# Second attention: a second level of pairwise sums on GpSimd

### Which function is being tuned?

```python
def _L1_attn_ref(x, Wq, Wk, Wv, Wo, Kq, Kk):
    B, L, D_MODEL, H, HD, FD = (1, 256, 256, 16, 64, 64)
    EPS = 1e-12
    ...
    def _feature_map(t, K):
        f = jnp.einsum('hdf,bhld->bhlf', K, t)
        feats = jnp.concatenate([jax.nn.softmax(f, axis=-1), jax.nn.softmax(-f, axis=-1)], axis=-1)
        return jnp.maximum(feats, EPS)
    q = _heads(x @ Wq)
    k = _heads(x @ Wk)
    v = _heads(x @ Wv)
    qf = _feature_map(q, Kq)
    kf = _feature_map(k, Kk)
    kv = jnp.cumsum(kf[:, :, :, None, :] * v[..., None], axis=2)
    o = jnp.einsum('bhlf,bhldf->bhld', qf, kv)
    z = jnp.einsum('bhlf,bhlf->bhl', qf, jnp.cumsum(kf, axis=2)) + EPS
    o = o / z[..., None]
    y = o.transpose(0, 2, 1, 3).reshape(x.shape[0], x.shape[1], H * HD)
    return y @ Wo
```

### What does the change do?

After the first pairwise sum, GpSimd adds the two halves of its result once more, into a new buffer of 16 columns for each group; it waits for its own first sum in between. VectorE's row sum reads that buffer, 512 columns in place of 1024.

```diff
+        quarter = sb("quarter", [P, 2, 2 * H1, F1 // 4])
...
             def folds(a, j):
 
-                s, half = a.b * 2 + j, F1 // 2
+                s, half, part = a.b * 2 + j, F1 // 2, F1 // 4
                 pool.wait_ge(S["exp_ready"], a.t * 2 + j + 1)
                 wait(pool, S["rec_ready"], a.t * 2 + j - 1)
                 f = feat[:, s, :, :, :].rearrange("p h s f -> p (h s) f")
-                pool.tensor_tensor(out=fold[:, j, :, :], in0=f[:, :, 0:half], in1=f[:, :, half:F1], op=ALU.add).then_inc(S["folded"], 1)
+                pool.tensor_tensor(out=fold[:, j, :, :], in0=f[:, :, 0:half], in1=f[:, :, half:F1], op=ALU.add).then_inc(S["half_folded"], 1)
+                pool.wait_ge(S["half_folded"], a.t * 2 + j + 1)
+                pool.tensor_tensor(out=quarter[:, j, :, :], in0=fold[:, j, :, 0:part], in1=fold[:, j, :, part:half],
+                                   op=ALU.add).then_inc(S["folded"], 1)
...
-                chain.done(dve.tensor_reduce(out=fsum[:, s, :], in_=fold[:, j, :, :], axis=AX, op=ALU.add))
+                chain.done(dve.tensor_reduce(out=fsum[:, s, :], in_=quarter[:, j, :, :], axis=AX, op=ALU.add))
```

More of the change, by code:

```diff
@@ L1592, in stage_attention1 @@
         names = ("xn_ready f_ps f_read ext_ready shift_ready exp_ready rec_ready mul_ready feat_ready v_ready "
-                 "t_ps t_read x_read x_low folded s_ps s_ready o_ps o_read y_ready w_ps h_ready steps").split()
+                 "t_ps t_read x_read x_low half_folded folded s_ps s_ready o_ps o_read y_ready w_ps h_ready steps").split()
         S = {n: K.sem("b_" + n) for n in names}
```

### What did one profiled run look like?

How to read it: one execution, slowest core, us unless ns; L and a number is a source line. 1 busy time by engine, 2 the same in 40 slices (tenths; PEclk the granted TensorE clock), 3 DMA queues, 4 the chain that set the end, 5 groups by cost and what they waited for, 6 DMA issues and landing times. The chain is left out here.

```text
span 1690.2 us, 28938 instructions
## 1 busy us (share of the span) xinstructions
PE 1460.3 (86%) x9639; PEld 1163.9 (69%) x9639; DVE 1131.1 (67%) x2363; ACT 746.4 (44%) x1351; POOL 765.8 (45%) x424
## 2 busy tenths in 40 slices
PE   3998898979998887765889888888768999999997
PEld 2887777879997554442667666676756677777775
DVE  7999992766664369885877877777536354444445
ACT  3666665511111236562434334343243366666661
POOL 0000000233331039983545354544242769999980
PEclk9999999989997798977999999999958999999999
DMA  4233330000000212437000000000011355565534
GB/s 202 105 145 149 131 130 0 0 1 1 0 0 18 86 42 100 139 84 146 1 1 1 0 0 0 0 0 1 0 52 40 137 217 196 208 225 205 194 137 162
DMA packets 53475, 137.59 MB, mean 81 GB/s; under 512 B 13568, under 2 KB 38496, under 8 KB 47264
## 3 DMA queue, kind: packets, MB, share of 16 engines
q1 hardware_dynamic: 49664, 126.45, 21.7%
q0 software_dynamic: 3744, 10.29, 1.7%
HBM read 118.15 MB, written 18.58 MB: 81 GB/s over the span
## 5 line engine op out<-in xcount | busy, mean ns | idle before, releaser
L2143 PE MATMUL g_u<-g_xg,w_b 128*128 128x256 bf16 x1518 | 172.5, 275 | 1.2 <-POOL w_b L1233 1.2
L1639 POOL TENSOR_TENSOR b_fold<-b_feat 128x1024 f32<-128x1024 f32 x32 | 75.1, 2347 | 215.0 <-ACT b_feat L1679 215.0
L2143 PEld LDWEIGHTS g_u<-g_xg,w_b 128*128 128x128 bf16 x1518 | 147.9, 99 | 22.2 <-POOL w_b L1233 1.4
L2155 PE MATMUL g_d<-w_b,g_hb 128*128 128x256 bf16 x1116 | 162.5, 275 | 0.0
L447 PE MATMUL ps_mean<-x,diag 128*128 128x256 f32 x512 | 119.7, 394 | 45.7 <-ACT diag L406 45.7
L2319 DVE TENSOR_TENSOR g_hf<-g_silu,g_u 128x256 f32<-128x256 f32 x186 | 75.8, 420 | 119.3 <-ACT g_silu L2260 119.0
L1753 PE MATMUL b_ps_f<-wb,b_xb 128*128 128x512 bf16 x576 | 140.2, 391 | 12.6 <-POOL b_xb L1651 10.3
L447 PEld LDWEIGHTS ps_mean<-x,diag 128*128 128x128 f32 x512 | 99.8, 197 | 64.9 <-ACT diag L406 45.9
L2155 PEld LDWEIGHTS g_d<-w_b,g_hb 128*128 128x128 bf16 x1116 | 94.5, 97 | 64.4 <-issue 39.1
L1395 POOL TENSOR_TENSOR h<-h,e_rnd 128x512 f32<-128x512 f32 x64 | 133.3, 2118 | 8.2 <-ACT e_rnd L1451 8.0
L1233 POOL TENSOR_TENSOR w_b<-w_f,w_b 128x2816 bf16<-128x2816 f32 x24 | 132.7, 5528 | 5.5 <-ACT w_b L1218 5.5
(11 more groups left out here) (258 smaller groups left out, 3368.6 us busy)
## 6 DMA issues: line engine op xcount, KB each, us to landing
w_f<-in_f_up SPq DMA_DIRECT2D x24, 1408.0 KB
x<-in_x SPq DMA_DIRECT2D x16, 2048.0 KB, 7.7
w_f<-in_f_down SPq DMA_DIRECT2D x24, 640.0 KB
e_grow<-gates SPq DMA_DIRECT2D x8, 1024.0 KB, 4.7
g_xr<-slots SPq DMA_DIRECT2D x23, 260.0 KB, 6.9
slots<-zero SPq DMA_DIRECT2D x1, 5888.0 KB, 23.1
w_f<-expert_outputs SPq DMA_DIRECT2D x8, 512.0 KB, 8.2
e_wu_f<-in_f_up SPq DMA_DIRECT2D x8, 352.0 KB, 5.3
```

What stands on the lines that cost most here:

```text
L1639: pool.tensor_tensor(out=fold[:, j, :, :], in0=f[:, :, 0:half], in1=f[:, :, half:F1], op=ALU.add).then_inc(S["folded"], 1)
L2143: last = pe.matmul(ps_u[bank][:, half * SB:(half + 1) * SB], wb[:, slot, wh, w0:w0 + P], x(xh, kc), start=(i == 0), stop=(i == len(parts) ...
L2155: last = pe.matmul(ps_d[n.b][:, a * D:(a + 1) * D], hb[0:w, n.b, hh, c, a * P:(a + 1) * P], wb[0:w, slot, wh, w0:w0 + D], start=(i == 0), ...
```

### How long did it take before?

| what | us |
|---|---|
| median of 3 runs | 1688.79 (1688.7 to 1692.04) |
| the profiled execution's own time | 1691.95 |
| its span in the trace | 1690.2 |
| busy: TensorE / VectorE / GpSimd / ScalarE | 1460.3 / 1131.1 / 765.8 / 746.4 |
| first and last start of the fold on GpSimd | 781.5 and 1189.2 |

### Faster or slower?

Change in run time: +1.3%.

With the change the kernel takes 1712.38 us (median of 4 runs, 1711.5 to 1715.4), against 1690.01 us (1688.7 to 1692.04) for the kernel before, run beside it: ratio 1.0131, 95% interval 1.0113 to 1.0149. It is slower by 22 us. The profiled execution took 1711.5 us, with a span of 1709.7 us.

What follows compares the result with a forecast made beforehand. It took a loop through VectorE, ScalarE and GpSimd to bound the second attention, 16 tiles of 27.05 us; one added GpSimd sum per tile lies on it: 16 x 1.3 = 21 us, 1688.8 + 21 = 1709.5 us, range 1704 to 1715.

Steps and rivals of the forecast that it cites:

- VectorE's wait for the second scaling: Second attention, VectorE's last loop instruction: 1.77 us, 30.6 us in all, once per tile; puts GpSimd's four instructions on the loop.
- 4.2 us of idle time: GpSimd, after the first pair sum of each tile: the sum added there falls into this idle time.
- halving the row sums: VectorE, two row sums per tile, 1.21 us each: perhaps 0.6 us saved twice, off the loop, so buys nothing.
- The rival: VectorE's own order sets the step: 2 x 0.6 us off each of 16 tiles, about 1670 us; faster given 0.05.
- 1.25 us for the added sum: GpSimd, after the second pair sum, ahead of both scalings: 512 columns written, estimated between 0.68 us for 256 and 2.35 for 1024.
- the wait on GpSimd's own result: GpSimd, before the sum added after the second pair sum: 0.05 to 0.1 us, once per tile.
- this term: GpSimd's sum added after the second pair sum, with its wait: 16 x 1.3 = 21 us.

### Why was the prediction right?

The main cause, outright: a step of this attention is a loop through VectorE, ScalarE and GpSimd, and one of the two added GpSimd sums, the keys', lies on it, 16 times, 1.36 us each. With that sum alone the kernel took 1711.58 us, as with the whole change (1712.38); with the other added sum alone it took 1693.03 us, and the kernel before 1691.04 us beside them.

*What sets the step.* The prediction took VectorE's wait for the second scaling, 1.77 us in every inner tile, as the sign that GpSimd's run of instructions (the keys' pair sum, a scaling, the low part of the next tokens, a second scaling) is on the loop. That held: the wait is 1.77 to 1.87 us in the inner tiles both before and after, whether GpSimd's part of a step, from the keys' pair sum to VectorE's second bound (its maximum with 1e-12 over the keys' features), is 11.15 or 12.51 us, so whatever is added to that part moves VectorE's next tile by as much. (It read 16 such waits as one per tile. Fifteen are for the second scaling; one, 1.97 us, is for the first tile's first scaling, and the last tile has none. Nothing hangs on it.) The link from VectorE to ScalarE stands in the timeline of all engines of the kernel before, 1000 to 1030 us; the next pair sum for the keys started at 1027.43 us, right behind this exponential:

```profile
1024.19 1.21 DVE L1873 TENSOR_TENSOR b_feat<-b_ext,b_ps_f 128x1024 f32<-128x1024 f32 x1
1025.43 1.91 ACT L1679 ACTIVATE b_feat<-b_feat 128x2048 f32<-128x2048 f32 x1 [0.92 <-DVE b_feat L1873]
```

*The sums for the queries.* It said that the sum added after the first pair sum falls into 4.2 us of idle time. It did: the idle time went from 4.30 to 2.94 us, and with this sum alone the 15 steps from the first of the keys' pair sums to the last took 402.88 us against 402.82.

*The gain.* It said that halving the row sums (0.6 us saved each; 0.53 measured, 1207 to 681 ns) buys nothing. Halving them without the added sums gave 1693.62 us, no gain over 1691.04, and undoing the halving under the added sums gave 1710.51 us, no loss. The rival, 1670 us if VectorE's own order set the step, fell with both.

What VectorE saved agrees with the Trainium skill, "VectorE: DVE Perf Modes", section "The perf-mode tier table", where `tensor_reduce` has the plain rate alone. The page gives no time for it; here 512 columns fewer saved 526 ns, about 1.03 ns a column, which fits one rate. The skill's "GPSIMD Engine Reference", section 4.1, sends elementwise adds and row reductions to VectorE, not GpSimd; here the sum that takes 512 columns off the row sum cost GpSimd 1284 ns, more than twice what VectorE was spared, which agrees.

*The price.* It estimated 1.25 us for the added sum and 0.05 to 0.1 us for the wait on GpSimd's own result, 21 us for 16 tiles, 1709.5 us. Measured were 1.28 us and 0.08 us; GpSimd's part of a step grew by 1.35 us, 20.3 us in 15 steps and 1.4 in the last, 21.7 in all. The 2.9 us between 1709.5 and the measured 1712.38 us go to three small things: the kernel before ran at 1690.0 and not 1688.8 us beside it, this term was 0.7 us short, and one term was missing, 1.6 us in VectorE's part of the loop (from the second bound to the keys' next exponential), which went from 205.66 to 207.29 us in 15 steps. They add up to 3.5 us; the 0.6 us too many are less than the runs of the kernel before differ by (1688.7 to 1692.04).

The missing 1.6 us come from TensorE. It waits for the second bound, too, 2.2 us where it was 1.3 to 1.6, and behind that wait its granted clock fell in some steps. In the thirteen steps from 850 to 1200 us the projection behind the wait (twelve matmuls) took 3.31 to 4.44 us in eight, and VectorE's part of these eight grew by 1.57 us together. In the other five the projection took 2.75 us, as in all thirteen before, and VectorE's part grew by 0.01 us each.

The timelines of all engines, first of the kernel before (1000 to 1030 us), then after the change (1005 to 1060 us), show the wait and the projection behind it:

```profile
1012.89 1.09 PE L1764 MATMUL b_ps_t<-ident,b_feat 128*128 128x128 f32 x8 [1.47 <-DVE b_feat L1887]
1013.81 2.75 PE L1753 MATMUL b_ps_f<-wb,b_xb 128*128 128x512 bf16 x12
```

```profile
1022.68 1.27 PE L1768 MATMUL b_ps_t<-ident,b_feat 128*128 128x128 f32 x8 [2.22 <-DVE b_feat L1891]
1023.74 4.30 PE L1757 MATMUL b_ps_f<-wb,b_xb 128*128 128x512 bf16 x12
...
1028.92 0.16 DVE L1907 TENSOR_SCALAR b_den<-b_ps_o 128x4 f32<-128x4 f32 x1 [0.37 <-PE b_ps_o L1786]
```

The same twelve matmuls take 4.30 us instead of 2.75, the values of the tile before come late, and VectorE waits 0.37 us for them in the middle of its part, where it did not wait before. That the clock is what makes them slow is read from the profile, below. Why it fell in eight steps and not in five, behind the same wait, is open; no run changed that wait alone. In each profile with the keys' sum VectorE's part took 207.3 us; with halved row sums and no added sum it took 206.98, so a term of nearly this size can come without the added sum.

### What carries over to other kernels?

Find the loop that sets a step before weighing work against work: cut the step at the waits that recur in every tile, and see on which side of each the change adds and removes. Here, taking work from the engine that waits at the end of the step bought nothing, and work added to the run of the engine that it waits for cost all that was added; the same instruction a few microseconds earlier, in that engine's idle time, was free. A level of sums moved from VectorE to GpSimd gained nothing even where GpSimd was idle (1693.03 us with the queries' alone), because VectorE's row sums were not on the loop.

### What did the runs show of the hardware?

TensorE's granted clock fell behind the longer waits, but not behind each of them. The windows of the projection's line, for the kernel before and then after the change (stretch, length, TensorE busy time with the number of matmuls, weight loads, granted clock, DMA share, GB/s):

```profile
1012.80:1017.30 4.50, 2.75 (x12) 1.18 (x12) 1.00 0.00 0
```

```profile
1022.60:1028.20 5.60, 4.30 (x12) 1.66 (x12) 0.70 0.00 0
```

At 1.00, 2.4 GHz, the twelve matmuls took 2.75 us. After the change the stretch's mean is 0.70, between 1.00 and the half, 1.2 GHz, and part of them ran at the lower level. Ahead of it TensorE had been busy for only 0.78 us of the 3 us from 1020 to 1023, with 2.22 us of waiting in it; in the kernel before, with a wait of 1.47 us, the clock stayed at 1.00. One step earlier the same wait of 2.22 us, with 0.78 us busy from 991.5 to 994.5, was followed by no fall (timeline of TensorE after the change, 988 to 1000 us):

```profile
994.17 1.09 PE L1768 MATMUL b_ps_t<-ident,b_feat 128*128 128x128 f32 x8 [2.22 <-DVE b_feat L1891]
995.10 2.75 PE L1757 MATMUL b_ps_f<-wb,b_xb 128*128 128x512 bf16 x12
```

Counted over the thirteen steps from 850 to 1200 us of each kernel, the projection was slower than 2.75 us in none before (waits of 1.29 to 1.58 us), in four with halved row sums and no added sum (1.77 to 1.92 us), and in eight after the change (2.21 to 2.23 us). Over 850 to 1150 us the mean was 1.00 before and with the queries' sum alone, and 0.96 in the three kernels with the keys' sum. In the kernel with halved row sums and no added sum it was 0.98. The Trainium skill, "TensorE: Matmul & The Clock Gate", Part 1, says that the clock has these two levels and that idleness brings it down and activity up again. The traces agree on the levels (0.50 from 813.8 to 819.5 us with halved row sums and no added sum, 1.00 from 850 to 1150 us before) and on falls behind waits.

A bound on VectorE (2048 columns) took 1.23 us by itself and 1.67 us where GpSimd ran the low part and the second scaling beside it; the second scaling took 4.60 us and the first, which has no bound beside it, 3.62. The skill's "GPSIMD Engine Reference", section 8, says that the two engines share their SBUF interfaces, and that GpSimd collides with VectorE's instructions in a two-port mode or with two SBUF inputs; these rows agree with a collision and do not show in which mode the bound ran. Which of the two is held up changed with their order: in one step, with halved row sums and no added sum, the second scaling started 1.16 us ahead of the first bound and took 3.63 us, and the bound took 3.55. As the bound moved together with the scaling, the change altered that little: both scalings took 130.7 us before and 130.6 after in all.
